# A node table loaded as 96 rows, one row and the tail, and source nodes loaded from ScalarE's queue, in a graph kernel's prologue

## The edit

The source nodes are loaded through ScalarE's DMA queue, behind the same wait for the padding, in place of SyncE's. The table `xhi` (98 partitions, of which the last holds the tail of 84 nodes) is loaded by three DMAs: rows 0 to 95, row 96, and the tail; before there were two, rows 0 to 96 and the tail. VectorE waits for one landing more.

```diff
+    assert NHI // 16 * 16 < NHI - 1
 ...
                 sp.wait_ge(pads, 2)
-                for t, e, ld in ((dst_i[:, :, :], dst, ld_dst), (src_i, src, ld_src)):
-                    full, rest = by_tile(e)
-                    sp.dma_start(t[:, 0:NB - 1, :], full).then_inc(ld, 16)
-                    sp.dma_start(t[0:LASTQ, NB - 1, :], rest).then_inc(ld, 16)
-
                 full, rest = by_tile(dst)
+                sp.dma_start(dst_i[:, 0:NB - 1, :], full).then_inc(ld_dst, 16)
+                sp.dma_start(dst_i[0:LASTQ, NB - 1, :], rest).then_inc(ld_dst, 16)
                 sp.wait_ge(prev_set, 1)
 ...
             sp.wait_ge(xhi_set, 1)
-            sp.dma_start(xhi[0:NHI - 1, :], x[0:(NHI - 1) * P, :].rearrange("(h l) d -> h (l d)", l=P)).then_inc(ld_xhi, 16)
+            for h0, h1 in ((0, NHI // 16 * 16), (NHI // 16 * 16, NHI - 1)):
+                sp.dma_start(xhi[h0:h1, :], x[h0 * P:h1 * P, :].rearrange("(h l) d -> h (l d)", l=P)).then_inc(ld_xhi, 16)
 ...
-            v.wait_ge(ld_xhi, 32)
+            v.wait_ge(ld_xhi, 48)
 ...
         @block.scalar
         def _(a):
+            a.wait_ge(pads, 2)
+            full, rest = by_tile(src)
+            a.dma_start(src_i[:, 0:NB - 1, :], full).then_inc(ld_src, 16)
+            a.dma_start(src_i[0:LASTQ, NB - 1, :], rest).then_inc(ld_src, 16)
             a.wait_ge(r0_ld, 32)
             a.wait_ge(acc_zero, 1)
```

## The program it belongs to

```python
z = x @ fc_w.T                                     # layer 0
e = leaky_relu((z @ a_src)[src] + (z @ a_dst)[dst], 0.01)
w = exp(e - max over edges of the same dst)
h = x + sum over dst of w / sum(w) * z[src]
x1 = layernorm(h)
m = concat([x1[src], edge_attr]) @ msg_w + msg_b   # layer 1
out = layernorm(x1 + x1 @ self_w + self_b + mean over dst of m)
```

## The kernel as it stood

| what | value |
|---|---|
| time, median of 3 runs | 6503.2 us (6501.03 to 6503.39) |
| the profiled execution: its time, its span | 6501.5 us, 6499.7 us |
| busy: PE, DVE, ACT, POOL | 71%, 64%, 61%, 70% |
| first and last start of a gather of layer 0 (L631) | 36.1 us, 4022.6 us |
| first issue of the `prev_i` loads (L426), last of them (L428) | 14.65 us, 25.84 us |
| store of the source indices, 1568 KB in 112 rows (L474), issue to landing | 8.1 us |
| `xhi`, 3104 KB in 97 rows (L476), issue | 33.95 us |
| VectorE idle before L882, behind TensorE's L1417 | 46.2 us, until 170.07 us |
| TensorE clock granted, mean | 0.841 of full speed |

### Its profile

How to read it: one execution, slowest core, us unless ns; L and a number is a source line. 1 busy time by engine, 2 the same in 40 slices (tenths; PEclk the granted TensorE clock), 3 DMA queues, 4 the chain that set the end, 5 groups by cost and what they waited for, 6 DMA issues and landing times.

```text
span 6499.7 us, 177850 instructions
## 1 busy us (share of the span) xinstructions
PE 4587.5 (71%) x37698; PEld 3649.5 (56%) x37699; DVE 4145.6 (64%) x17872; ACT 3938.2 (61%) x9817; POOL 4575.5 (70%) x4793
## 2 busy tenths in 40 slices
PE   2555566665566666556666567789899989898997
PEld 1444455554455455445545456666666766666667
DVE  4754555555555555455555566677777777777776
ACT  0555565565566566556656666467676767676772
POOL 6577777777777777777777775277776767676772
PEclk9877787787777778778877887699999999999996
DMA  2222222222222222222222222211111111111111
GB/s 69 45 40 40 42 42 42 41 42 41 40 42 42 41 42 42 40 41 42 42 41 42 42 42 39 46 27 29 30 28 27 28 28 27 28 27 27 28 27 27
DMA packets 664705, 243.18 MB, mean 37 GB/s; under 512 B 572106, under 2 KB 587764, under 8 KB 664002
## 3 DMA queue, kind: packets, MB, share of 16 engines
q0 software_dynamic: 152112, 158.10, 12.7%
q1 hardware_dynamic: 511989, 78.71, 6.9%
HBM read 221.91 MB, written 14.53 MB: 36 GB/s over the span
## 4 chain that ended last, share of the span: by engine, by line
PE 33%; issue 27%; DVE 14%; ACT 12%; ACTq 7%; DVEq 5%; another core or an unknown queue 1%; SPq 0%; DMA 0%; POOL 0%; POOLq 0%
PE MP L1370 7%; PE MP L1561 6%; ACT rank_rows_t L1664 5%; PE MP L1572 4%; PE EDP L1555 3%; DVEq L1189 3%; ACT L L1675 3%; DVE rank_rows_t L1227 3%; PE EDP L1449 3%; PE HB L1555 3%; ACTq L1675 3%; DVE acc L1201 3%; PE MP L1368 2%; ACTq L1645 2%; ACT acc L1656 2%
## 5 line engine op out<-in xcount | busy, mean ns | idle before, releaser
L631 POOL DMA_INDIRECT arena<-in_x_dram,idxg x3125 | 2964.5, 949 | 1020.2 <-issue 964.1
L683 POOL DMA_INDIRECT arena<-x_by_node,L x1589 | 1532.6, 964 | 621.3 <-issue 451.4
L946 DVE SCALAR_TENSOR_TENSOR L<-iota,loT,EDP 128x128 f32<-128x128 f32 x3136 | 957.9, 342 | 720.9 <-PE EDP L1449 715.5
L1561 PE MATMUL MP<-arena 128*128 128x192 bf16 x9457 | 1192.9, 247 | 0.3 <-ACT arena L1767 0.3
L1368 PE MATMUL MP<-zrow 1*99 1x512 bf16 x782 | 350.1, 448 | 1180.2 <-DVE U L972 720.7
L1655 ACT ACTIVATE acc<-MP 99x511 f32 x782 | 466.5, 596 | 1101.5 <-PE MP L1370 964.0
L1767 ACT ACTIVATE arena<-EDP 128x392 bf16<-128x392 f32 x1536 | 764.0, 499 | 471.1 <-PE EDP L1555 471.0
L1370 PE MATMUL MP<-U,L 128*99 128x128 f32 x6256 | 1041.4, 319 | 0.0
L1370 PEld LDWEIGHTS MP<-U,L 128*99 128x99 f32 x6256 | 851.6, 193 | 207.2 <-issue 207.2
L1561 PEld LDWEIGHTS MP<-arena 128*128 128x128 bf16 x9457 | 861.6, 99 | 166.2 <-issue 2.8
L1767 ACT ACTIVATE arena<-HB 128x392 bf16<-128x392 f32 x1536 | 741.7, 497 | 174.2 <-PE HB L1555 168.9
(11 more groups left out here) (288 smaller groups left out, 5882.1 us busy)
## 6 DMA issues: line engine op xcount, KB each, us to landing
arena<-in_x_dram,idxg POOLq DMA_INDIRECT x3125
L<-in_edge_attr_dram SPq DMA_DIRECT2D x781, 64.0 KB
arena<-x_by_node,L POOLq DMA_INDIRECT x1589, 2.4
tile_lists<-lsb SPq DMA_DIRECT2D x25, 128.0 KB, 2.2
acc<-in_x_dram SPq DMA_DIRECT2D x1, 3104.0 KB
L<-tile_lists SPq DMA_DIRECT2D x96, 32.0 KB
arena<-in_x_dram SPq DMA_DIRECT2D x13, 224.0 KB
x_by_node<-arena SPq DMA_DIRECT2D x13, 224.0 KB
```

Source lines behind the costliest of these rows:

```text
L631: g.indirect_dma_start(Gt[:, half * BT + k * GT + j, :], None, x[:, :], bass.IndirectOffsetOnAxis(ap=idxg[:, half, k * GT + j:k * GT + j + ...
L683: g.indirect_dma_start(ring[:, s % 2 * GT + j, :], None, x1_dram[:, :], bass.IndirectOffsetOnAxis(ap=lst_idx[:, s, 2 * GT + j:2 * GT + j + ...
L946: return v.scalar_tensor_tensor(out=selj[:, j, :], in0=iota[:, :], scalar=loT[:, bass.ds(q0 + j, 1)], in1=EDb[sl][:, j, :], op0=ALU.is_equ ...
L1561: mm = t.matmul(SB, A[half][:, h, :], X[:, half * HH + h, :], start=(half == 0 and h == 0), stop=(half == 1 and h == HH - 1), skip_group_c ...
```

## Measured

The edit hardly moved the run time (-0.32%).

| | before | after |
|---|---|---|
| median, 6 runs each | 6503.3 us (6495.65 to 6509.35) | 6476.66 us (6471.93 to 6494.69) |
| ratio to before, 95% interval | | 0.9968, 0.9956 to 0.9979 |
| span of the profiled execution | 6499.7 us | 6471.9 us |
| first gather of layer 0 starts | 36.1 us | 35.3 us |
| 112th gather, the last of block 0, starts | 185.7 us | 201.9 us |

The kernel is faster. The interval allows a gain of 14 to 29 us (6503.3 x 0.0021 and x 0.0044); 38 us were forecast. The medians differ by 26.6 us, the ratio of 0.9968 stands for 21 us.

A forecast was written before the change was run, and what follows sets the result against it. GpSimd's gathers were taken to bound layer 0: its wait of 40.0 us plus 6 us for the start, less some 8 us for held gathers, gave 38 us and 6465 us, range 6450 to 6480 us.

The forecast's parts named there:

- the table in 96 rows lands in about 20 us: Node table load before layer 0: 96 rows should spread over sixteen DMA engines and land in about 20 us.
- GpSimd's wait: After block 0's gathers in layer 0: GpSimd's idle 39.98 us until VectorE's first scores would go.
- the 97 rows went through one DMA engine: Node table load before the change: 97 rows look like one DMA engine's work, some 135 us at 23 GB/s.
- the comparison: VectorE's L906 during block 0's gathers: its 4.74 us were expected to hold a gather on GpSimd.
- The clearing of acc: VectorE's clearing during block 0's gathers: its 10.94 us may hold a gather on GpSimd.
- The earlier start: Start of layer 0: loads behind the source load start up to 9 us earlier, counted as 6 us.
- The rest of layer 0 and layer 1: After block 1's start: GpSimd keeps its lead of 30 to 41 us through layer 0; layer 1 only shifts.

## Afterwards

### Why the size was missed and the direction was not

**The main cause of the measured gain.** The table of nodes, 3104 KB, came in 97 rows at under 30 GB/s and held up the small weights behind it in SyncE's queue, the last of which was issued only at 94.76 us. TensorE waited for it until 168.81 us, VectorE for TensorE, and GpSimd for VectorE's first scores, 39.98 us with nothing to do. GpSimd's gathers set the pace of layer 0, so this wait was in the time. With the table in 96 rows, one row and the tail alone, the kernel took 6473.8 us against 6499.54 us (ratio 0.9959, 0.9948 to 0.9971); with the source load moved alone, 6500.12 us (ratio 1.0). So the cut of the table is the cause; the source load on ScalarE's queue starts the 113th gather, the first of block 1, about 1 us earlier (203.18 against 204.22 us without it), too little for the times to show. The forecast had this step right: the table in 96 rows lands in about 20 us, VectorE goes on at about 123 us, scores near 175 us, and GpSimd's wait is gone. Measured, TensorE's product began at 122.63 us, VectorE's first scores were done at 174.17 us, and the wait was gone.

That the 97 rows went through one DMA engine is an inference, not shown, from the rate and from the engines' mean busy share. The share was 0.20 with the table and the gathers and 0.11 with the gathers alone, and 0.09 of 16 engines is 1.4 engines; between 40 and 60 us after the change it was 0.85. No view here shows single engines. The Trainium skill, page "DMA: Bandwidth & Descriptors", section "Why a DMA increments its semaphore by 16 and not by 1", states the rule: a DMA uses the largest number of engines up to 16 that divides the size of the slowest dimension on both of its sides. By it 97 rows use one engine and 96 rows or the 112 of the source indices use 16; the rates agree, 26 to 30 GB/s for the table before and about 147 after (172 less the gathers' 25, an estimate from the windows).

**Why it was not 38 us.** The sum took GpSimd's wait of 40.0 us, added 6 us for an earlier start and took off some 8 us for VectorE's operations that would now hold gathers. Measured on the 113th gather, the lead is 226.66 - 203.18 = 23.5 us. Its terms give 23.7: 40.0, and 0.8 for the start, less 0.9 us more than before for the gather held under the product over the table, and less 3.6 and 12.6 us for those held under the comparison of destinations and the clearing of `acc`. Over layer 0 the lead is 25.9 us, at the end of the span 27.8 us. Two terms were mis-sized, by about 9 and 5 us; a third, the comparison, was 1 us smaller than its 4.7 us.

1. *The clearing of acc.* The forecast said that it "may" hold a gather, for its row's 10.94 us at most; of the 8 us taken off, 4.7 were the comparison's, which leaves some 3 for the clearing. It held one for 13.53 us instead of 0.95 us, 12.6 us lost. With ScalarE clearing the same words in 11.08 us, no gather was held by the clearing, the 113th gather started at 190.90 us and the kernel took 6462.07 us (ratio to the kernel before 0.9945, 0.9932 to 0.9959); the slowest of its five runs, 6466.47 us, is below the fastest with the whole change, 6471.93 us. So it is VectorE's instruction that stops GpSimd. The row also understates its length: 2.66 us of VectorE's idle time stand ahead of it with nothing to wait for. The gather that it held began at 153.12 us and at 0.95 us would have been over before the row's start at 154.83 us, and with ScalarE clearing, VectorE's next instruction behind the same wait had no gap ahead of it. By this 2.66 + 10.94 = 13.60 us for 13,056 elements per partition are 1.04 ns each, next to 1.06 ns in the product over the table (8.67 us for 8192). The forecast read the 10.94 us and not the gap.

   The Trainium skill, page "SBUF — State Buffer", section "Who interferes with whom", states that a VectorE instruction with at most one SBUF input and outside the two-port modes does not contend with GpSimd. Here a clearing, which has no input and at 1.04 ns per element was hardly faster than the product with two inputs, held a gather for 13.53 us; the measurement decides.

2. *The earlier start.* Moving the source load to its own queue let SyncE issue the small loads of `prev_i` (the last destination of each preceding tile), on which the first gather waits, 9.2 us earlier, at 5.43 us instead of 14.65 us, and 6 us of that were counted. They were in only 0.8 us earlier, at 26.72 instead of 27.49 us, and the first gather started 0.8 us earlier. With the source load held back until they had landed they were in at 18.75 us, so it is the source load beside them that costs the 8 us. The forecast named a sharing of the DMA engines and took off 3 us of the 9 for it; the source load took nearly everything. By which way is open: the engines' mean busy share had fallen below 0.3 by 16 us, while the second of the three loads was still being issued until 24.84 us. The Trainium skill, page "DMA: Bandwidth & Descriptors", section "Issuing engines are not separate DMA queues", states that DMAs started by several engines run on the same 16 DMA engines, so that a second issuing engine saves only the time to initiate. The trace agrees: issued 9.2 us earlier, the loads landed 0.8 us earlier.

**The rest of layer 0 and layer 1** only shifted, as forecast, up to scatter. From the last gather of layer 0 to the first of layer 1 the profiled executions took 217.0 us before, 208.2 us after and 222.5 us with the cut of the table alone, though nothing in the program differs there; the one with the source load held back took 228.5 us. This scatter of some 20 us, whose cause is open, is of the size of the spread of the runs (6471.93 to 6494.69 us) and bounds how finely a gain can be read. That the median moved by 26.6 us and the ratio stands for 21 us is within it.

**What stays open.** Whether the small weights issued ahead of a 97-row table would help was not tried; VectorE would still have needed the table itself, and by the rate of the DMA windows (52 GB/s up to 160 us, 25 for the gathers alone) that was in only at about 160 us, an estimate. So how much of the wait was the weights' and how much the table's own is not told apart; the cut of the table removed both. Which property of the clearing lets it stop GpSimd, where a reduction of similar length does not, is open too.

### What to carry to other kernels

Count the rows of a large load: a row more than a multiple of 16 can cost most of the bandwidth (here 97 rows against 96), so cut off the odd rows into a DMA of their own, and look at what stands behind it in the same queue. When a change lets one engine's big operations run earlier, list what the other engines will be doing at that time; here VectorE's clearing moved from GpSimd's idle time into its gathers and gave back a third of what the lead would have been (12.6 of 36.1 us), and giving the clearing to the idle ScalarE won it back. Small loads moved up by giving a large one a queue of its own landed hardly earlier here (0.8 us for 9.2 us), as the large one still ran beside them; holding it back brought them in 8 us sooner and the first gather 3.6 us.

### What the runs showed of the hardware

- VectorE's clearing of 128 x 13,056 f32 held a gather on GpSimd for 13.53 us in place of 0.95 us (13.54 us in two other runs that left it on VectorE); the same clearing by ScalarE (11.08 us) held none.
- VectorE's operations with two SBUF operands held a gather to their end: the product over the table (8.67 us) one for 9.22 us, the comparison (4.74 us) one for 4.51 us. The reduction of 98 x 8192 f32 between them (8.69 us, one operand) let gathers of 0.95 us pass.
- The row of the large clearing starts late: 2.66 us of idle time ahead of it belong to it, since the gather that it held had started 1.71 us before the row and would have taken 0.95 us.
- 3104 KB in 97 rows moved at an estimated 26 to 30 GB/s and held up the issue of the small loads behind them until 94.76 us; in 96 rows, one row and the tail they came at about 147 GB/s, and the last small load was issued at 41.96 us.
